# Three small TensorE steps of an attention and expert-layer kernel moved two slots later in the batch

## What was changed

oT goes from group 0, slot 6 to group 1, slot 0. The product out goes from group 1, slot 0 to slot 2, and zT from group 1, slot 2 to slot 4. avT stays in group 0, slot 4; qv stays in group 1, slot 6, and yT in group 2, slot 0. The statistics of the sum and their gathering follow out and stand in slots 3, 4 and 5 of group 1 where they stood in 1, 2 and 3.

```diff
 SMALL = [
-    (0, 0, "qv", "act", 1, 1), (0, 2, "logit", "dve", -2, 0), (0, 4, "avT", "dve", 0, 0), (0, 6, "oT", "act", -1, 0),
-    (1, 0, "out", "dve", -1, 0), (1, 2, "zT", "act", 2, 0), (1, 6, "qv", "act", 2, 0),
+    (0, 0, "qv", "act", 1, 1), (0, 2, "logit", "dve", -2, 0), (0, 4, "avT", "dve", 0, 0),
+    (1, 0, "oT", "act", -1, 0), (1, 2, "out", "dve", -1, 0), (1, 4, "zT", "act", 2, 0), (1, 6, "qv", "act", 2, 0),
     (2, 0, "yT", "act", -1, 0), (2, 2, "hid", "act", -1, 0), (2, 4, "avT", "dve", 0, 0), (2, 6, "hid", "act", -1, 1),
...
-                    if j == 1:
+                    if j == 3:
                         v.wait_ge(light_dve, light_reads("out", k))
                         statistics(x2, stat_b, (0, 1), st2_q)
-                    elif j == 2:
+                    elif j == 4:
                         statistics(x2, stat_b, (2, 3), st2_q)
-                    elif j == 3:
+                    elif j == 5:
                         need(v, y_norm, TT * k)
                         gather(stat_b, mv_b, st2_q, k, stat_b_done)
```

## The program it belongs to

```python
x = x + attention(layernorm(x))   # 8 batches, 512 tokens, 128 channels, 16 heads of 8
x = x + experts(layernorm(x))     # 8 experts of 512 slots, two experts for each token
...
xw  = einsum('bhtd,hde->bhte', x_h, w_att_val)
att = softmax(einsum('bhte,bhse->bhts', xw, x_h) / sqrt(d))
o   = einsum('bhts,bhsd->bhtd', att, x @ wv_w.T + wv_b)      # heads put side by side again
attention = o @ out_w.T + out_b
...
logits = relu(x @ rw1 + rb1) @ rw2 + rb2                     # router, top 2 of 8
y = expert(dispatched rows), weighted by the router and summed
```

## Where the time went without the edit

| | before |
|---|---|
| median of 3 runs | 547.19 us (545.93 to 548.9) |
| profiled execution | 546.97 us |
| its span | 545.2 us |
| TensorE busy | 473.4 us (87%) |
| VectorE busy | 422.6 us (78%) |
| ScalarE busy | 340.9 us (63%) |
| GpSimd busy | 330.3 us (61%) |
| chain that ended last | PE 68%, DVE 12%, DMA 5%, issue 5%, POOL 4%, ACT 3% |

### Profiler output for the unedited kernel

How to read it: one execution, slowest core, us unless ns; L and a number is a source line. 1 busy time by engine, 2 the same in 40 slices (tenths; PEclk the granted TensorE clock), 3 DMA queues, 4 the chain that set the end, 5 groups by cost and what they waited for, 6 DMA issues and landing times.

```text
span 545.2 us, 9668 instructions
## 1 busy us (share of the span) xinstructions
PE 473.4 (87%) x2975; PEld 168.4 (31%) x2975; DVE 422.6 (78%) x997; ACT 340.9 (63%) x666; POOL 330.3 (61%) x761
## 2 busy tenths in 40 slices
PE   4599999999999999999999999999998615999910
PEld 2132223222322332332233223222223212777610
DVE  6899899988998999899989989989952431344454
ACT  2028878888788888878887887888796201222100
POOL 5965444545384658867885885787375673355530
PEclk9999999999999999999999999999999765999975
DMA  7346645366554564362534334275110002355159
GB/s 209 60 77 118 148 105 117 88 126 117 119 102 110 108 102 93 78 87 41 105 63 59 68 70 86 41 93 76 19 24 6 3 5 60 93 149 138 45 183 308
DMA packets 127915, 50.39 MB, mean 92 GB/s; under 512 B 105850, under 2 KB 120012, under 8 KB 127864
## 3 DMA queue, kind: packets, MB, share of 16 engines
q1 hardware_dynamic: 123064, 44.82, 40.1%
q0 software_dynamic: 3072, 2.52, 1.6%
q10 hardware_dynamic: 1728, 2.43, 1.2%
HBM read 13.64 MB, written 14.78 MB: 52 GB/s over the span
## 4 chain that ended last, share of the span: by engine, by line
PE 68%; DVE 12%; DMA 5%; issue 5%; POOL 4%; ACT 3%; SPq 2%; POOLq 0%; ACTq 0%; DVEq 0%
PE ps L504 18%; PE ps L472 13%; PE ps L490 11%; DVE neg_max L953 7%; PE ps L601 5%; PE ps L615 5%; PE ps L544 5%; ACT probs L668 3%; PE ps L534 3%; POOL dispatched_rows L1277 2%; PE ps L539 2%; DMA expert_rows<-q,meta 1%; PE ps L553 1%; DMA probs<-expert_rows 1%; PE ps L548 1%
## 5 line engine op out<-in xcount | busy, mean ns | idle before, releaser
L953 DVE TENSOR_REDUCE neg_max<-ps 128x1 f32<-128x512 f32 x512 | 323.5, 683 | 25.6 <-PE ps L490 23.0
L668 ACT ACTIVATE probs<-ps 128x512 f32<-128x512 f32 x512 | 275.4, 603 | 54.2 <-PE ps L472 53.8
L504 PE MATMUL ps<-probs,va 128*25 128x512 f32 x1024 | 135.6, 602 | 0.4 <-ACT probs L668 0.4
L490 PE MATMUL ps<-ks,qs 64*128 64x512 bf16 x512 | 124.8, 389 | 3.1 <-DVE neg_max L953 2.9
L472 PE MATMUL ps<-qm,ks 64*128 64x512 bf16 x512 | 112.8, 386 | 3.0 <-ACT probs L668 0.5
L472 PEld LDWEIGHTS ps<-qm,ks 64*128 64x128 bf16 x512 | 28.8, 92 | 165.0 <-ACT probs L668 130.6
L1277 POOL DMA_INDIRECT dispatched_rows<-rec,slot x56 | 55.9, 998 | 17.5 <-issue 15.6
L1158 POOL TENSOR_SCALAR qa<-neg_max 128x16 bf16<-128x16 f32 x32 | 8.4, 262 | 78.1 <-DVE neg_max L953 78.0
L1321 POOL DMA_INDIRECT expert_rows<-q,meta x32 | 31.4, 981 | 36.7 <-DVE q L1021 30.8
L490 PEld LDWEIGHTS ps<-ks,qs 64*128 64x128 bf16 x512 | 34.4, 95 | 31.5 <-DVE neg_max L953 23.5
L544 PE MATMUL ps<-yT,rw_s 128*128 128x512 f32 x64 | 37.2, 673 | 1.2 <-ACT yT L702 0.8
(11 more groups left out here) (158 smaller groups left out, 546.9 us busy)
## 6 DMA issues: line engine op xcount, KB each, us to landing
expert_rows<-blank SPq DMA_DIRECT2D x16, 256.0 KB, 2.9
w<-in_L_ffn_ew_dram SPq DMA_DIRECT2D x16, 256.0 KB, 3.2
probs<-expert_rows SPq DMA_DIRECT2D x16, 256.0 KB, 5.0
dispatched_rows<-blank SPq DMA_DIRECT2D x4, 520.0 KB, 3.1
rec_l<-dispatched_rows SPq DMA_DIRECT2D x8, 260.0 KB, 4.1
x_all<-in_L_attn_x_dram SPq DMA_DIRECT2D x8, 256.0 KB, 4.6
out_dram<-probs ACTq DMA_DIRECT2D x8, 256.0 KB, 4.7
dispatched_rows<-rec,slot POOLq DMA_INDIRECT x64, 2.2
```

Of the source, the lines that this page charges most:

```text
L490: pe.matmul(side_bank("plain", X, 2 * u + i), qs[X % 2][head, pair, tt * P:(tt + 1) * P], ks[X % 4][head, pair, :], start=True, stop=True) ...
L504: mm = pe.matmul(acc[32 * h:32 * h + VSTEP, :], va[b % 3][:, st, at:at + VSTEP], probs[:, st, h, :], start=(n == 0 and st == 0), stop=(n = ...
L668: act.activation(probs[:, st, 2 * pair + i, :], act_bank("exp", G, 2 * j + i), ACT.Exp, scale=SCALE).then_inc(act_read, 1)
L953: v.tensor_reduce(neg_max[X % 2][:, pair, tt, i, :], side_bank("plain", X, 2 * u + i), AXIS.X, ALU.max, negate=True).then_inc(dve_read, 1)
```

## A guess before measuring

TensorE was taken as the pace-setter of the attention part (68% of the chain of waits). Five batches at about 2.5 us (12.5 us) and 2.4 us for the first two were taken as 547.2 + 14 = 561 us, range 552 to 568.

## On the chip

Slower: a run takes 2.7% more time than it did.

The changed kernel takes 561.85 us (median of 6 runs, 561.21 to 564.35) against 547.35 us for the kernel before in the same series: a ratio of 1.0269, with a 95% interval of 1.0248 to 1.029. The profiled execution took 561.66 us with a span of 559.9 us, 14.7 us more than the span before.

A forecast was written before the change was run, and what follows sets the result against it.

The forecast's parts named there:

- The change moves work and adds none: Whole kernel: the change adds and removes no work; it moves the statistics two slots later.
- the heads' scaling: TensorE ahead of oT: in the window's waits it never waits for this scaling, so no gain was seen.
- The delay: GpSimd's normalisation starts 3.0 us later, without slack: eight slots take 12.18 us, so two about 3.0 us.
- The stall at yT: TensorE's transposition yT waits for GpSimd's last tile: about 1.3 us; about 1.2 us in the first two batches.
- The rest of the delay, at the first scores of group 3: Scores waiting for qm: the full 3.0 us arrive, 1.3 already paid at yT; about 2.5 us together in five batches.
- The sign that qm had no slack: First scores of group 3 already wait for qm, at 214.46 us; that wait shows in three batches.
- In the first two batches the scores had slack: First two batches: no dispatch stands ahead and the maxima have slack, so yT alone costs, 2.4 us.
- the drained end: Last batch: drained, so the delay costs nothing there.
- The way to the other side: VectorE works through up to four full banks during TensorE's stall, TensorE catches up: 547 us; within 0.5%: 6%.

## Review

### Why the prediction was right

TensorE meets the delay at two places: at yT, its transposition of the tiles that GpSimd normalises, and at the first scores of a batch's last group (group 3), which read qm, a transposed copy of what GpSimd stores next.

- **The main cause is that the statistics of the sum come two slots later and GpSimd, working in order, passes the delay on to TensorE.** With only the statistics moved, and every TensorE step in its old place, the kernel took 561.73 us; the whole change took 561.85 us, and the kernel before about 547.3 us. With the change's TensorE order and the statistics drawn together in two slots, their gathering back in its old slot, it took 551.99 us. Of the 4.7 us that stayed, 3.9 us come from this bunching, which made TensorE wait 0.78 us more in each of five batches; the same bunching in the old order took 552.94 us and lost the same 0.78 us in each.
- **The change moves work and adds none.** TensorE's busy time rose by 6.2 us, 4.5 us of it where yT's transpositions were stretched by their waits, and the other engines' stayed within 2.2 us; the slots in which oT, out and zT were moved came out at -0.3 us over seven batches. The forecast that TensorE never waited for the heads' scaling, so nothing was to be gained there, held.
- **The delay was put at 3.0 us.** In the middle batch GpSimd began to normalise 5.74 us later than before (203.42 against 197.68 us); 3.07 us of that were there at the batch's start, so 2.67 us are new. GpSimd's wait itself grew by 3.36 us (2.76 to 6.12), because the maxima of group 1's slot 1, which GpSimd stores first, came earlier by 0.69 us: out no longer stood ahead of them. So the delay was put 0.3 us too high. The Trainium skill, "Perfetto Trace Analysis", on the tensor engine's instructions, says that ScalarE, VectorE and GpSimd are strict FIFO; the trace agrees: the dispatch that started at 201.73 us before waited behind the normalisation until 207.47 us.
- **The stall at yT was put at about 1.3 us (1.2 us in the first two batches), 8.9 us in all.** It was 1.05 to 1.07 us in five batches and 1.81 us in the last two, also 8.9 us. The last two are longer because zT and qv, which prepare the batch after next, are no longer there ahead of yT: TensorE reaches yT sooner (1.76 us after GpSimd began to normalise, against 2.56 us a batch earlier) and waits longer. The sum was right by luck, two errors that cancel.
- **The rest of the delay, at the first scores of group 3, was put at 2.5 - 1.3 = 1.2 us in each of five batches, 6 us.** This term was over-sized: it was 0.99, 1.20, 1.46 and 0.34 us in four batches, 4.0 us, and none in the last. The sign that qm had no slack was read from waits of the weight load (2.8 us in three batches of the kernel before); TensorE itself waited for qm only 0.2 us there. In the first two batches the scores had slack, as forecast. With GpSimd's two dispatches moved out of the way, the changed kernel's waits for qm, of weight load and products together, fell from 12.5 to 2.6 us (3.0 us in the kernel before), and it took 558.46 us, with yT's stalls left whole.
- **Three small amounts were not foreseen:** 0.5 us at a side bank in batch 2, 1.6 us at a lower clock in batch 7, and 0.7 us at the start, which the drained end gave back. The first two, 2.1 us, made up by luck for the 2.0 us that the qm term had too much. The forecast's terms add up to 14.9 us, of which it took 14 without a reason; measured were 14.5 us. So the path and the two stalls were right, but that 561 us came within 1 us of 561.85 us is luck in part.
- **The way to the other side, that VectorE works through its full banks while TensorE stalls and TensorE then catches up, did not happen.** VectorE's idle time ahead of the maxima rose from 25.6 to 38.0 us, and from a stall at yT to the end of its batch the distance to the kernel before never shrank by more than 0.03 us.

### What to carry to other kernels

When a step moves, follow its result over the other engines to the next place where the busiest engine waits: the moved TensorE steps were free, and the price was paid six and fourteen slots behind out, by way of two engines in order. An idle wait of an engine off the critical path (GpSimd's 2.8 us for the statistics) is a warning when the work behind it, here the copy qm, already arrives nearly in time: such a wait has little slack (in the middle batch 2.67 us of new delay cost TensorE about 2.0 us). Small steps on an engine that frees the banks of the busiest engine are best spread one to a slot: here two slots of bunched statistics on VectorE (78% busy) cost 0.78 us in each of five batches, and a second product in a slot that already had the values' products about 1.5 us.

### What was not expected of the hardware

In batch 7, TensorE's clock fell right after the stall at yT (1.81 us). Batch 6 had the same stall (1.82 us) and kept its clock. The windows of the kernel after, batch 6's stall first: stretch in us, its length, busy us of PE, PEld, DVE, ACT and POOL, granted clock, share and rate of the DMA.

```profile
358.00:360.60 2.60, 1.50 (x8) 0.67 (x8) 1.69 (x4) 0.96 (x3) 2.43 (x5) 1.00 0.01 3
360.60:363.00 2.40, 2.40 (x18) 0.56 (x14) 1.91 (x5) 2.40 (x6) 1.98 (x4) 1.00 0.02 3
...
404.00:408.00 4.00, 3.62 (x28) 0.71 (x20) 4.00 (x12) 2.81 (x6) 1.78 (x4) 1.00 0.00 0
408.00:410.60 2.60, 1.68 (x8) 0.67 (x8) 1.52 (x4) 0.97 (x3) 2.43 (x5) 1.00 0.00 0
410.60:412.60 2.00, 2.00 (x12) 0.25 (x10) 1.75 (x6) 1.41 (x4) 1.67 (x3) 0.58 0.02 2
412.60:415.00 2.40, 2.40 (x10) 0.63 (x10) 0.10 (x1) 1.73 (x4) 1.52 (x4) 0.64 0.35 66
415.00:418.00 3.00, 3.00 (x26) 1.04 (x24) 0.84 (x4) 3.00 (x8) 2.68 (x3) 1.00 0.32 51
```

Through yT's stall in batch 7 (1.68 us busy of 2.60) the clock was still full; right behind it the granted clock was 0.58 and 0.64, stretches spent mostly at the lower level of 1.2 GHz, and then 1.00 again. The same products with the values (eight matmuls in the trace) then took 1.75 us instead of 1.06, and a hid product 1.82 us instead of 1.12:

```profile
410.68 1.75 PE L504 MATMUL ps<-probs,va 128*25 128x512 f32 x8
...
412.90 1.82 PE L544 MATMUL ps<-yT,rw_s 128*128 128x512 f32 x2
```

This cost 1.6 us once in the profiled execution. The stalls of about 1 us in the five earlier batches show no such loss of pace; the run with only the statistics late lost 1.60 us in batch 6 after a yT stall of 1.72 us, where its granted clock was 0.73 from 359 to 364 us. The Trainium skill, "TensorE: Matmul & The Clock Gate", Part 1, says that the throttled clock is the default state and that activity releases it; the trace agrees in so far as the fall came behind a stretch with less activity and ended during steady work. What exactly sets the moment of the fall is open: batch 6 had been busy for less of its stall (1.50 us of 2.60) and kept the clock, and with the dispatches moved out of GpSimd's way TensorE stalled 1.81 us in batches 6 and 7 and lost nothing more.
